# A graph network with its encoder run table by table, four steps gathered between, and five steps in sixteen with row-by-row loads

## The edit

Three things are changed.

- The encoder computes all 14 units (a unit is a pair of chunks) of p_tab, then all 14 of q_tab, with four stage buffers and four PSUM banks. The loads of destinations and indices are issued later, between the stores; only the indices of the first four steps are loaded early. The fused weights are made after the sixth unit, in other PSUM banks.
- GpSimd issues the gathers of the first four steps once p_tab is stored, ahead of the flags and of q_tab.
- The steps with a row-by-row tile are 3, 6, 9, 12 and 15 of every 16 (64 a layer, where there were 51), and their pieces are dealt evenly: piece q of step m is due at 5m - 25 + 4q fifths of a step.

```diff
-AHEAD_OF = 5
-SINGLES = GROUPS - 1
+SINGLE_STEPS = [m for m in range(STEPS - 1) if m % 16 in (3, 6, 9, 12, 15)]
+SINGLES = len(SINGLE_STEPS)
-RANGES_AFTER = 10
+RANGES_AFTER = 20
+UNITS = 2 * ENC_PAIRS
+STAGES = 4
+ENC_STORED = 16 * UNITS // STAGES
+FUSED_AFTER = 6
+PRE = 4
...
         def has_singles(m):
-            return m % GROUP == GROUP - 1 and m // GROUP < SINGLES
+            return m in SINGLE_STEPS
...
-        def pieces_at(m):
-            due = [(m + AHEAD_OF - q, q) for q in range(PIECES)]
-            if m == 0:
-                due = [(GROUP - 1, q) for q in range(PIECES) if GROUP - 1 + q <= AHEAD_OF]
-            return [(at, q) for at, q in due if at < STEPS and has_singles(at)]
+        def pieces_between(a, b):
+            return [(m, q) for m in SINGLE_STEPS for q in range(PIECES) if a <= max(5 * m - 25 + 4 * q, 0) < b]
...
# SyncE
-            sp.dma_start(dst_steps, io["dst_steps"]).then_inc(steps_in, 16)
-            sp.dma_start(dst_i[:], io["dst"]).then_inc(dst_in, 16)
-            sp.dma_start(first_i, io["dst_first"]).then_inc(first_in, 16)
-            sp.dma_start(idx_all[:], io["src"]).then_inc(idx_all_in, 16)
-            sp.dma_start(raw_nodes, io["src_single"]).then_inc(nodes_raw, 16)
-            for i in range(ENC_PAIRS):
+            sp.dma_start(idx_all[:, 0:PRE, :], io["src"][:, 0:PRE, :]).then_inc(idx_first_in, 16)
+            for u in range(UNITS):
+                i, s = u % ENC_PAIRS, u % STAGES
                 halves = 2 if i + ENC_PAIRS < CHUNKS else 1
-                sp.wait_ge(enc_staged, i + 1)
+                table = p_tab[0] if u < ENC_PAIRS else q_tab[0][0:NPAD, :]
+                sp.wait_ge(enc_staged, u + 1)
                 settle(sp)
-                for t, table in enumerate((p_tab[0], q_tab[0][0:NPAD, :])):
-                    sp.dma_start(enc_rows(table, i), enc_stage[i % 2][:, 0:halves, t].rearrange("p h j f -> p h (j f)")).then_inc(stored[i % 2], 16)
+                sp.dma_start(enc_rows(table, i), enc_stage[s][:, 0:halves].rearrange("p h j f -> p h (j f)")).then_inc(stored[s], 16)
+                if u == 1:
+                    sp.dma_start(dst_steps, io["dst_steps"]).then_inc(steps_in, 16)
+                if u == 4:
+                    sp.dma_start(dst_i[:], io["dst"]).then_inc(dst_in, 16)
+                if u == 7:
+                    sp.dma_start(first_i, io["dst_first"]).then_inc(first_in, 16)
+                if u == ENC_PAIRS:
+                    sp.dma_start(idx_all[:, PRE:, :], io["src"][:, PRE:, :]).then_inc(idx_all_in, 16)
+                    sp.dma_start(raw_nodes, io["src_single"]).then_inc(nodes_raw, 16)
...
                     for g in range(2, GROUPS):
-                        single_rows(sp, mybir.EngineType.SP, l, GROUP * (g - 2) + GROUP - 1, 0, SP_ROWS, sp_singles)
+                        for m, q in pieces_between(0 if g == 2 else 5 * (GROUP * (g - 1) - 6), 5 * (GROUP * g - 6)):
+                            single_rows(sp, mybir.EngineType.SP, l, m, PIECE * q, PIECE, sp_singles)
                         group_inputs(n0 + g, g)
                         group_windows(l, n0 + g, g)
...
# GpSimd, ahead of its flags
+            pool.wait_ge(idx_first_in, 16)
+            for s in range(STAGES):
+                pool.wait_ge(stored[s], 16 * len(range(s, ENC_PAIRS, STAGES)))
+            for m in range(PRE):
+                for t in range(gathers_of(m)):
+                    pool.indirect_dma_start(
+                        out=p_src[m][:, t, :], out_offset=None, in_=p_tab[0][0:NODES, :],
+                        in_offset=bass.IndirectOffsetOnAxis(ap=idx_all[:, m, t:t + 1], axis=0)).then_inc(ahead[m], 16)
             passes, slow = load_flags(pool)
...
-                    for m in range(STEPS):
+                    for m in range(0 if l else PRE, STEPS):
...
-                        if m == (EARLY if l else 0):
+                        if m == (EARLY if l else PRE):
                             all_stored(pool, l, FAST_CHUNKS)
...
# ScalarE, in the loop over steps
-                        for at, q in pieces_at(m):
+                        for at, q in pieces_between(5 * m, 5 * m + 5):
                             single_rows(act, mybir.EngineType.Activation, l, at, SP_ROWS + q * PIECE, PIECE, act_singles)
```

More of the change, by code:

```diff
@@ L168, in build @@
         p_src = [p_src_all[:, s] for s in range(GATHER_SLOTS)]
-        dst_steps = p_src_all[0:STEPS // 2, 0:4].rearrange("p s g f -> p (s g f)").bitcast(I32).rearrange("p (j e) -> p j e", j=2)
+        dst_steps = sums[0:STEPS // 2, ENC_PAIRS * CHUNK:ENC_PAIRS * CHUNK + 2 * STEP].bitcast(I32).rearrange("p (j e) -> p j e", j=2)
         hot_all = [sb(f"hot{s}", [128, GROUP * BLOCKS, HOT]) for s in range(2)]
@@ L186, in build @@
         both = pre_all[:].rearrange("p s g f -> p (s g f)")
-        raw_nodes = zr[0:GROUPS, 0:128].bitcast(I32)
-        offsets = p_src[ROW_SLOTS].rearrange("p t f -> p (t f)")[0:GROUPS, 0:128].bitcast(I32)
+        raw_nodes = zr[0:SINGLES, 0:128].bitcast(I32)
+        offsets = p_src[ROW_SLOTS].rearrange("p t f -> p (t f)")[0:SINGLES, 0:128].bitcast(I32)
         src_seen = [dst_flat[:, 0:STEP], both[0:LATE_ROWS, :].bitcast(I32)]
@@ L208, in build @@
         stage = sb("stage", [CPART, 2, 4, HID])
-        enc_stage = [p_src_all[0:CPART, 4 + 2 * s:6 + 2 * s].rearrange("p a g f -> p (a g f)").rearrange(
-            "p (h t j f) -> p h t j f", h=2, t=2, j=4) for s in range(2)]
+        enc_stage = [p_src_all[0:CPART, 4 + s].rearrange("p g f -> p (g f)").rearrange("p (h j f) -> p h j f", h=2, j=4) for s in range(STAGES)]
         hid = sb("hid", [HID + 1, CHUNK])
@@ L291, in build @@
         enc_staged = sem("enc_staged")
-        stored = [sem(f"stored{s}") for s in range(2)]
+        stored = [sem(f"stored{s}") for s in range(STAGES)]
+        idx_first_in = sem("idx_first_in")
+        ahead = [sem(f"ahead{s}") for s in range(PRE)]
         idx_in = [sem(f"idx_in{h}") for h in range(2)]
@@ L366, in stored_before @@
         def stored_before(l, c):
-            return 32 * (c + CHUNKS * l + ENC_PAIRS // 2)
+            return 32 * (c + CHUNKS * l) + ENC_STORED
         def all_stored(eng, l, chunks=CHUNKS):
-            eng.wait_ge(stored[0], 32 * (chunks * l + ENC_PAIRS // 2))
+            eng.wait_ge(stored[0], 32 * chunks * l + ENC_STORED)
             if l == 0:
-                eng.wait_ge(stored[1], 32 * (ENC_PAIRS // 2))
+                for s in range(1, STAGES):
+                    eng.wait_ge(stored[s], ENC_STORED)
         def enc_rows(table, i):
@@ L460, in single_rows @@
             for at in range(first, first + n, PIECE):
-                here = offsets[m // GROUP:m // GROUP + 1, at:at + PIECE]
+                here = offsets[nth_single(0, m):nth_single(0, m) + 1, at:at + PIECE]
                 starts = nc.values_load_multi_w_load_instructions(
@@ L467, in single_rows @@
                                   table[bass.ds(start, ROW_BYTES)].unsqueeze(0)).then_inc(landed[nth_single(l, m) % SINGLE_SEMS], 16)
-        def pieces_at(m):
-            due = [(m + AHEAD_OF - q, q) for q in range(PIECES)]
-            if m == 0:
-                due = [(GROUP - 1, q) for q in range(PIECES) if GROUP - 1 + q <= AHEAD_OF]
-            return [(at, q) for at, q in due if at < STEPS and has_singles(at)]
+        def pieces_between(a, b):
+            return [(m, q) for m in SINGLE_STEPS for q in range(PIECES) if a <= max(5 * m - 25 + 4 * q, 0) < b]
         def nth_single(l, m):
-            return l * SINGLES + m // GROUP
+            return l * SINGLES + SINGLE_STEPS.index(m)
         def chunk_stages(m):
@@ L531, in chunk_rows @@
             return rows[bass.ds(c, 1), 0:n].rearrange("o p j f -> (o p) j f")
-        enc_ps_of = [(sum_ps, zr_ps), (n_ps, pq_ps)]
+        enc_ps_of = [sum_ps, zr_ps, n_ps, pq_ps]
+        fused_ps = [work_ps[:, 512 * l:512 * (l + 1)] for l in range(LAYERS)]
         def pq_view(ps, n=CPART):
@@ L679, in _ @@
                             chunk_nodes(g // 2 + 1)
-                    single_rows(sp, mybir.EngineType.SP, l, STEPS - 1 - GROUP, 0, SP_ROWS, sp_singles)
+                    for m, q in pieces_between(5 * (GROUP * (GROUPS - 1) - 6), 5 * STEPS):
+                        single_rows(sp, mybir.EngineType.SP, l, m, PIECE * q, PIECE, sp_singles)
                     if l == 0:
@@ L758, in _ @@
                     if l:
-                        pool.wait_ge(stored[0], 32 * (FAST_CHUNKS * (l - 1) + CHUNKS - 1 + ENC_PAIRS // 2))
+                        pool.wait_ge(stored[0], 32 * (FAST_CHUNKS * (l - 1) + CHUNKS - 1) + ENC_STORED)
                         pool.wait_ge(slots_clear, EARLY * l)
-                    for m in range(STEPS):
+                    for m in range(0 if l else PRE, STEPS):
                         k, r = l * STEPS + m, (l * STEPS + m) % ROW_SLOTS
@@ L779, in _ @@
             with pool.Else():
+                for m in range(PRE):
+                    pool.wait_ge(ahead[m], 16 * gathers_of(m))
```

(57 more changed lines are left out.)

## The program it belongs to

```python
h = x @ enc_W + enc_b                                   # 12500 nodes, 64 features
for l in range(3):
    cat = concatenate([h[src], h[dst], edge_attr_16])   # 212500 edges, dst sorted
    m = relu(cat @ msg_W1[l] + msg_b1[l]) @ msg_W2[l] + msg_b2[l]
    agg = segment_sum(m, dst, 12500)
    h = gru_cell(agg, h, gru_Wih[l], gru_Whh[l], gru_bih[l], gru_bhh[l])
out = layernorm(x + relu(h @ ro_W1 + ro_b1) @ ro_W2 + ro_b2)
```

## Where the time went without the edit

| what | value |
|---|---|
| median of 3 runs | 6175.3 us (6174.79 to 6177.97) |
| the profiled execution's own time | 6177.6 us |
| its span in the profile | 6175.7 us |
| PE / PEld busy | 2908.3 us (47%) / 1605.8 us (26%) |
| DVE busy | 3544.6 us (57%) |
| ACT busy | 345.3 us (6%) |
| POOL busy | 4624.7 us (75%) |
| chain that ended last | POOL 65%, issue 23%, SPq 6%, DVE 2%, DMA 2%, PE 1% |
| DMA | 351296 packets, 308.60 MB, mean 50 GB/s |

### One profiled run, no edit

The page is one execution under the profiler, slowest core; times in us unless marked ns, Lnnn a source line. Parts: engine busy times, 40 slices in busy tenths (PEclk is TensorE's granted clock), DMA queues, the critical chain, the costliest instruction groups (busy, mean ns, idle before and its releaser), DMA issues.

```text
span 6175.7 us, 71924 instructions
## 1 busy us (share of the span) xinstructions
PE 2908.3 (47%) x7178; PEld 1605.8 (26%) x7178; DVE 3544.6 (57%) x4655; ACT 345.3 (6%) x542; POOL 4624.7 (75%) x4865
## 2 busy tenths in 40 slices
PE   4444444444444554444444444445444444444444
PEld 3222222222222322222222222233222222222222
DVE  5555555555555565555555555556555555555556
ACT  1000000000000000000000000000000000000001
POOL 6777777777777777777777777777777777777776
PEclk6665666666666665556555655556656666565666
DMA  5222222222222122222222222222222222222221
GB/s 134 50 49 49 49 49 50 49 49 49 48 48 49 44 52 48 48 48 48 48 48 48 48 48 48 48 44 51 48 48 48 48 48 48 48 48 46 47 47 36
DMA packets 351296, 308.60 MB, mean 50 GB/s; under 512 B 149219, under 2 KB 237373, under 8 KB 350423
## 3 DMA queue, kind: packets, MB, share of 16 engines
q0 software_dynamic: 155328, 159.79, 13.6%
q1 hardware_dynamic: 118127, 110.17, 6.3%
q10 hardware_dynamic: 77328, 33.96, 2.2%
HBM read 280.52 MB, written 22.83 MB: 49 GB/s over the span
## 4 chain that ended last, share of the span: by engine, by line
POOL 65%; issue 23%; SPq 6%; DVE 2%; DMA 2%; PE 1%; ACT 0%; ACTq 0%; DVEq 0%; POOLq 0%
POOL p_src L776 65%; SPq L466 4%; SPq L462 1%; DVE work_ps L1466 1%; DMA p_src<-p_tab 1%; DMA p_src<-p_tab,idx_all 1%; DMA q_tab<-p_src 1%; DVE p_src L1463 0%; PE bank L922 0%; PE bank L982 0%; DVE folds L1501 0%; PE bank L983 0%; PE bank L807 0%; DVE state L1520 0%; PE work_ps L925 0%
## 5 line engine op out<-in xcount | busy, mean ns | idle before, releaser
L776 POOL DMA_INDIRECT p_src<-p_tab,idx_all x4798 | 4566.5, 952 | 1508.5 <-issue 1465.9
L1463 DVE TENSOR_TENSOR p_src<-work_ps,p_src 128x512 f32<-128x512 f32 x624 | 430.7, 690 | 2374.2 <-DMA p_src<-p_tab,idx_all 2112.1
L938 PE MATMUL bank<-hot,folds 128*128 128x96 f32 x2496 | 653.3, 410 | 1786.0 <-DVE folds L1501 1734.1
L925 PE MATMUL work_ps<-w_edges,msg 128*128 128x512 f32 x1248 | 1110.4, 989 | 13.5 <-DMA windows_sb<-q_tab 13.5
L938 PEld LDWEIGHTS bank<-hot,folds 128*128 128x128 f32 x2496 | 525.8, 292 | 2053.5 <-DVE folds L1501 1941.4
L1496 DVE SCALAR_TENSOR_TENSOR work_ps<-work_ps,rel 128x1024 f32<-128x1024 f32 x624 | 768.4, 1231 | 21.6
L1466 DVE TENSOR_TENSOR work_ps<-p_src,bank 128x1024 f32<-128x1024 f32 x624 | 766.8, 1229 | 21.2
L1501 DVE TENSOR_REDUCE folds<-work_ps 128x256 f32<-128x1024 f32 x624 | 757.7, 1214 | 0.0
L935 PE MATMUL bank<-hot,counts 128*34 128x96 bf16 x416 | 67.2, 255 | 905.2 <-DVE folds L1501 905.2
L982 PE MATMUL bank<-state,gate_w 128*128 128x468 f32 x324 | 265.3, 918 | 435.2 <-ACT chunk_sum L1126 309.3
L926 PE MATMUL bank<-pick 97*128 97x256 f32 x624 | 313.3, 604 | 0.0
(11 more groups left out here) (165 smaller groups left out, 1573.1 us busy)
## 6 DMA issues: line engine op xcount, KB each, us to landing
p_src<-p_tab ACTq DMA_DIRECT2D x9792, 0.2 KB
p_src<-p_tab SPq DMA_DIRECT2D x9792, 0.2 KB
p_src<-p_tab,idx_all POOLq DMA_INDIRECT x4830
msg<-in_edge_k SPq DMA_DIRECT2D x156, 256.0 KB
pick<-rel_tab SPq DMA_DIRECT2D x312, 96.0 KB
windows_sb<-q_tab ACTq DMA_DIRECT2D x312, 24.0 KB
windows_sb<-q_tab SPq DMA_DIRECT2D x312, 24.0 KB
pick<-q_tab ACTq DMA_DIRECT2D x312, 24.0 KB
```

The costliest lines, as they stand in the source:

```text
L776: pool.indirect_dma_start(out=p_src[r][0:rows, t, :], out_offset=None, in_=p_tab[l][0:NODES, :], in_offset=bass.IndirectOffsetOnAxis(ap=id ...
L925: nc.tensor.matmul(edge_ps[k % 2], attrs[n % 2][:, s, :], w1_edges[:, l, :], start=True, stop=True)
L938: last = nc.tensor.matmul(fold_ps, folds[:, b, :], hot_all[n % 2][:, s * BLOCKS + b, 1:WINDOW + 1], start=(b == 0), stop=(b == BLOCKS - 1))
L1463: nc.vector.tensor_tensor(rows, edge_ps[k % 2], rows, ALU.add).then_inc(with_edge, 1)
```

## Expected

GpSimd, issuing row gathers at 1.258 us each, was taken as the limit. Gains of 49 us (gathers) and 21 us (start), together 70 us, gave 6105 us; 8 us off for lag made it 6113 us, range 6094 to 6150.

## Measured

Run time stayed within half a per cent, up by 0.49%.

The kernel with the change takes 6205.16 us (median; 6202.93 to 6210.3), beside 6175.6 us for the kernel before: ratio 1.0049, 95% interval 1.0038 to 1.0060. It is about 30 us slower, where 62 us less was forecast.

A forecast was written before the change was run, and what follows sets the result against it.

The forecast's parts named there:

- 21 us at the start: Before the first gather: input loads moved back, only the first table awaited, so the gather comes at 42 us, 21 us earlier.
- 49 us of gathers: GpSimd, all three layers: 64 row-by-row tiles a layer instead of 51 take away 39 gathers of 1.258 us, 49 us.
- 8 us off for lag: Layer ends: what remains of a lag in row loading shows there; 8 us taken off the gain, giving 6113 us.
- SyncE has a little more room: Row loading on SyncE: said to have a little more room than ScalarE, whose added pieces fit by about 2 us.
- the free time of ScalarE: Last layer, eight steps: ScalarE idled 15.8 us, two more row pieces need 13, so they fit by about 2 us.
- Six to seven steps of slack in the row slots keep GpSimd from stalling: Row slots between row loads and GpSimd: six to seven steps of slack prevent stalls, except lag remaining at each layer's end.
- The forecast's own rival: ScalarE sets the pace at about 81 us per eight steps, some 290 us lost, about 6395 us; slower was given 0.03.

## Review

### Why the prediction was wrong

It said 6113 us, from 21 us at the start, 49 us of gathers, and 8 us off for lag. The time was 6205.16 us, about 30 us more than before.

**The main cause.** In the first layer SyncE became the pace. It issues each row by itself, 0.40 us apiece, 320 rows in sixteen steps and about 151 us with its other loads; and in program order among them stand two things that belong to the first layer, a count shift (a small copy) that must wait until VectorE has added up the rows of the step before it, and a node load that waits for VectorE. These waits came to 9.4 us in sixteen steps, which then took 160.2 us, while GpSimd needs 154.7. With the shift's wait left out, the node loads asked for four steps later and the rows all kept, the kernel took 6130.0 us (ratio 0.9925 to the kernel before) and the first layer shrank from 2129.7 to 2055.2 us. With the same stand-in for the shift but the waits kept, it took 6203.7 us (1.0019) and 2120.4 us: the waits in SyncE's order make the difference. A loop closes: the rows wait behind the shift, the shift waits for VectorE, and VectorE waits for rows.

**The start: right in its number, in part by luck.** The forecast had the first gather at 42 us instead of 63.0, by striking out one 21.67 us wait of a store behind the input loads; it came at 42.59. The trace shows a different sum: before, six waits on stores, 35.6 us together, led to the first gather; with the new encoder 0.5 us of them is left, and about 14 us came back in a chain over a weight load (8.89 us) and TensorE's matmuls. No run takes the later loads, the four buffers and the wait for one table apart. With the new encoder and the early gathers alone the kernel took 6152.3 us, 0.38% less than before, so the gain is real where GpSimd sets the pace. With the rows alone the kernel took 6199.3 us and reached the second layer within 5 us of the whole change: behind a pace set by SyncE, whose first row load stands at 84.67 us before and 86.82 after, an early gather buys nothing.

**The gathers saved: right in two layers of three.** 13 x 1.258 = 16.3 us a layer were forecast; the second gained 14.4 us and the third, with the end, 15.7. The Trainium skill, page "DMA: Bandwidth & Descriptors", section "Issuing engines are not separate DMA queues", says that spreading DMAs over engines saves only the time on the issuing sequencer, usually small beside the DMA itself. For one row this case's trace agrees: 0.40 us of issue, and about 3 us in a row's DMA where it stands in the chain (2.79 us at 1669.76 us). But the DMAs of many rows overlap and their issues on one queue do not: 320 rows take about 128 us of SyncE's 160.2, while the DMA engines were 22% busy, and the issuing time is what ran out.

**The step that failed: "SyncE has a little more room".** The forecast counted the free time of ScalarE, from rows of the last layer, and gave SyncE one clause with no number. ScalarE's free time did carry what was put on it: the two later layers gained nearly all that was forecast, though in the third (4200 to 6000 us) ScalarE's row loads came to hold 24% of the chain. But free time in the last layer, on another engine, says nothing of the first layer of SyncE. The trace of the kernel before had the sign, in SyncE's waits of the first layer (70 to 2100 us):

```profile
SPq L635 <- DVE sums L1511: 389.0, 27, 16.1
```

SyncE already waited 389.0 us for the joins and was in 16% of the chain between 800 and 2000 us, while in the second layer (2200 to 3900 us) it was in none. By sums alone it still seems to fit, as an estimate from these numbers: 389.0 us are 30 us in sixteen steps, and four more pieces of rows take 26. But such waits do not shrink to nothing. In the program the shift stands behind the rows of step 9 and waits for step 7, and so on every eight steps, so SyncE is never far ahead of it. With the change 90.2 us of these waits remained, and they cost what the 389.0 had not, since SyncE no longer reached them early. With one single-row tile in five taken back in the first layer alone, it is early again (378.4 us of waits, at no cost), and the kernel took 6124.6 us, 0.85% less than before.

**"Six to seven steps of slack in the row slots keep GpSimd from stalling": half true.** The slots take up a lag that comes once. This one grew, by 5.5 us in the sixteen steps read above (160.2 less 154.7): it was passed on to GpSimd as 58 us of waits for joins, and what the slots had held came due at the end of the layer, 52 us in one piece, when the next layer's table had to be complete.

**The rivals.** The forecast's own rival, ScalarE as the pace and 6395 us, did not come. Too many rows by themselves are not the cause: with all of them and without the waits the first layer took 2055.2 us. What 18.8 us left at that layer's end come from is open. TensorE held by the late shift has a share of at most about 19 us: freeing it brought the ratio from 1.0049 to 1.0019, but the stand-in for the shift also saved SyncE about 15 us of issue. And the cure is not to hand the shift to ScalarE: that took 20 us off the kernel before (ratio 0.9968) and not 46. ScalarE's row loads then held 37.9% of the first layer's chain, and the shift's own DMA 3.3%. The wait for the node loads was never taken out by itself, so its share within SyncE's 9.4 us is open.

### What to carry to other kernels

- Before work goes onto a queue that issues DMAs, add up that queue's issue time and its waits in program order, stage by stage: the fullest stage decides, not the one that was looked at.
- A queue that both feeds a step and waits for that step's result is harmless while it arrives early; once it arrives late its waits are no longer free: here 9.4 us in 160.2 us made it the pace.
- Run-ahead buffers take up a lag once; a lag that grows comes due at the next point where everything must be complete.

### What the runs showed of the hardware

Single-row loads of 256 bytes cost 0.39 to 0.40 us each on SyncE, register loads included, and about the same on ScalarE (0.39 us with 32 rows in 12.51 us, 0.41 us with 64 rows in 26.3 us, both before). The count shift took SyncE 0.88 us to issue, a store of zeros of the same size to device memory 0.27 to 0.31 us. GpSimd's gather of 128 rows took 952 ns before, after, and with SyncE's waits left out: a quarter more single rows did not slow it. A queue that only issues such rows is in no busy share of the page: ScalarE stands there with 6%, while its 12,288 row loads at 0.4 us come to about 4900 us of the 6203.3.
